# The gate layer of a four-layer graph network: another order of the products on TensorE and of the messages on ScalarE and VectorE

**Profiler page.** One profiled execution on the slowest core, in us unless ns is written; L12 is line 12 of the kernel. 1 busy time (PEld: TensorE's weight loads), 2 busy tenths in 40 slices (PEclk: granted clock), 3 DMA queues, 4 the chain that ended last, 5 costly groups with the idle time before them and its releaser, 6 DMA issues. The chain is left out here.

```text
span 4293.6 us, 99514 instructions
## 1 busy us (share of the span) xinstructions
PE 3708.7 (86%) x19291; PEld 3129.0 (73%) x19292; DVE 2947.9 (69%) x9830; ACT 1715.7 (40%) x5153; POOL 2489.4 (58%) x2661
## 2 busy tenths in 40 slices
PE   8989999889999999785777777755999999999995
PEld 7777777777777777664566566633999998999994
DVE  5444444566666666876777777776877777778787
ACT  1111111122111112773555555555555555555552
POOL 7777777357777776005777777702444444444442
PEclk9999999999999999896999999977999999999996
DMA  8888877357777776004333333402665555555551
GB/s 252 259 250 246 244 236 233 98 158 236 233 233 233 231 231 185 1 8 99 106 106 106 106 106 106 105 9 91 172 169 167 169 168 166 166 169 168 168 168 52
DMA packets 435728, 687.93 MB, mean 160 GB/s; under 512 B 73040, under 2 KB 331307, under 8 KB 435499
## 3 DMA queue, kind: packets, MB, share of 16 engines
q0 software_dynamic: 142432, 416.79, 35.7%
q1 hardware_dynamic: 247995, 227.86, 17.1%
q10 hardware_dynamic: 45072, 41.05, 2.8%
HBM read 631.33 MB, written 54.08 MB: 160 GB/s over the span
## 5 line engine op out<-in xcount | busy, mean ns | idle before, releaser
L268 POOL DMA_INDIRECT l_rows<-p_table,l_idx x626 | 597.7, 955 | 635.4 <-ACT l_idx L255 534.6
L268 POOL DMA_INDIRECT l_rows<-x_table,l_idx x672 | 636.8, 948 | 271.2 <-issue 172.7
L268 POOL DMA_INDIRECT l_rows<-h_table,l_idx x626 | 603.1, 963 | 204.5 <-issue 159.0
L275 DVE TENSOR_SCALAR l_hot<-iota,rel_t 128x128 f32<-128x128 f32 (+1 forms) x2672 | 677.5, 304 | 51.9 <-issue 44.5
L268 POOL DMA_INDIRECT l_rows<-in_x,l_idx x626 | 593.6, 948 | 194.6 <-issue 189.4
L283 DVE TENSOR_TENSOR agg<-agg,l_seg 128x257 f32 (+1 forms) x1332 | 555.9, 417 | 189.7 <-issue 132.8
L1836 PE MATMUL l_p_core<-w,l_hidT 128*128 128x256 f32 x2504 | 591.0, 379 | 0.0
L1307 PE MATMUL l_seg<-l_rows,l_hot 128*128 128x257 f32 x1344 | 389.5, 416 | 203.3 <-DVE agg L283 184.1
L1836 PEld LDWEIGHTS l_p_core<-w,l_hidT 128*128 128x128 f32 x2504 | 474.5, 189 | 62.6
L536 PE MATMUL l_prod<-we,l_attr 128*128 128x256 f32 x1878 | 461.6, 382 | 4.6 <-issue 4.6
L825 PE MATMUL l_prod<-we,l_attr 128*128 128x256 f32 x1878 | 458.2, 380 | 0.0
(11 more groups left out here) (332 smaller groups left out, 7622.0 us busy)
## 6 DMA issues: line engine op xcount, KB each, us to landing
l_attr<-in_ea SPq DMA_DIRECT2D x626, 192.0 KB, 3.6
e_table<-l_made ACTq DMA_DIRECT2D x313, 128.0 KB
l_made<-e_table SPq DMA_DIRECT2D x313, 128.0 KB
l_attr<-in_ea SPq DMA_DIRECT2D x626, 64.0 KB
l_rows<-x_table,l_idx POOLq DMA_INDIRECT x672, 2.8
l_rows<-in_x,l_idx POOLq DMA_INDIRECT x626, 3.9
l_rows<-h_table,l_idx POOLq DMA_INDIRECT x626
l_rows<-p_table,l_idx POOLq DMA_INDIRECT x626
```

The costliest lines, as they stand in the source:

```text
L268: nc.gpsimd.indirect_dma_start(rows[:, j, e, :], None, table, bass.IndirectOffsetOnAxis(idx[:, j, e:e + 1], 0)).then_inc(gathered[j], 16)
L275: last = nc.vector.tensor_scalar(hot[:, j, e, :], k.iota[:, :], col(k.rel_t, s * G + e), None, ALU.is_equal)
```

**Starting point.**

| | before |
|---|---|
| median of three runs | 4299.01 us |
| the profiled execution | 4295.35 us |
| its span | 4293.6 us |
| busy PE, PEld, DVE, ACT, POOL in the whole span | 86%, 73%, 69%, 40%, 58% |
| 3600 to 4000 us (gate layer): PE, DVE, ACT, POOL busy | 394.36, 318.71, 219.58, 194.47 us |
| granted TensorE clock there | 1.00 |
| gate layer 3300 to 3900 us: times that the message product (L1770) ran | 153 |

**Computes.**

```python
ei = jnp.concatenate([x[src], edge_attr], axis=-1)      # 80000 x (256 + 64)
core = jnp.maximum(ei @ W1 + b1, 0.0) @ W2 + b2
gate = jax.nn.sigmoid(ei @ Wg + bg)
msg = gate * core
agg = jax.ops.segment_sum(msg, dst, num_segments=x.shape[0])
out = agg + x
...
```

**Patch.** On TensorE the four transposes of a pair come together and ahead of the wait for the stacked attributes, `segment` works three pairs behind and stands between `gates` and `times_w2`. On ScalarE the high part of the message is made two pairs behind at the start of a turn, and the stack of the next pair at its end. On VectorE the turn begins with the message of two pairs ago, then one-hots and the accumulation of four pairs ago, the gate sum, the low part of the message, and the low part of the next stack. The ring of one-hots has six places and not four.

```diff
+        HOTS = 6
-        hot = tmp("l3_hot", [P, R, G, P], FP32R)
+        hot = tmp("l3_hot", [P, HOTS, G, P], FP32R)
...
                 for u, i, j in pairs(act, slots=GRING):
                     b = j % 2
-                    if not isinstance(u, int) or u + 1 < NG:
-                        stack_up(u + 1, i + (j + 1) // GRING, (j + 1) % GRING)
+                    if reached(u, 2):
+                        split_high(u - 2, (j - 2) % GRING)
                     act.wait_ge(hid_made, u + 1)
...
-                    if reached(u, 1):
-                        split_high(u - 1, (j - 1) % GRING)
+                    if not isinstance(u, int) or u + 1 < NG:
+                        stack_up(u + 1, i + (j + 1) // GRING, (j + 1) % GRING)
...
-                there = Windows(k, dve, 3)
+                there = Windows(k, dve, 4)
...
-                    if not isinstance(u, int) or u + 1 < NG:
-                        stack_low(u + 1, j + 1)
                     if reached(u, 2):
-                        split_low(u - 2, (j - 2) % GRING)
-
-                    one_hots(nc, k, u, j % R, hot, hot_ready)
+                        message(u - 2, b)
+                    one_hots(nc, k, u, j % HOTS, hot, hot_ready)
+                    if reached(u, 4):
+                        accumulate(nc, k, dve, u - 4, there(u, j), seg[b], D, summed, added)
                     dve.wait_ge(gate_made, u + 1)
                     wait(dve, gate_in, u - 1)
                     V.tensor_tensor(gsum[:, b, :, :], p_gate[b][:, :, :], rows[:, j % R, :, D:2 * D], ALU.add).then_inc(gsum_in, 1)
-                    if reached(u, 1):
-                        message(u - 1, 1 - b)
-                    if reached(u, 3):
-                        accumulate(nc, k, dve, u - 3, there(u, j), seg[1 - b], D, summed, added)
+                    if reached(u, 2):
+                        split_low(u - 2, (j - 2) % GRING)
+                    if not isinstance(u, int) or u + 1 < NG:
+                        stack_low(u + 1, j + 1)
...
-                chosen = Slots(k, pe, 2)
+                chosen = Slots(k, pe, 3)
...
                     pe.wait_ge(gathered[j % R], turn(i, j) * 16 * G + 16 * G)
-                    pe.wait_ge(stacked, u + 1)
                     wait(pe, hid_in, u - 1)
                     for c in range(DC):
-                        f = slice(c * P, (c + 1) * P)
                         for e in range(G):
-                            mm(p_hid[b][:, c, e * P:(e + 1) * P], rows[:, j % R, e, f], k.ident[:, :], is_transpose=True, start=(e == 0), stop=False)
+                            mm(p_hid[b][:, c, e * P:(e + 1) * P], rows[:, j % R, e, c * P:(c + 1) * P], k.ident[:, :], is_transpose=True,
+                               start=(c == 0 and e == 0), stop=False)
+                    pe.wait_ge(stacked, u + 1)
+                    for c in range(DC):
                         for part in (w_high, w_low):
-                            last = mm(p_hid[b][:, c, :], part[:, f], stack[:, b, :, :], start=False, stop=(part is w_low))
+                            last = mm(p_hid[b][:, c, :], part[:, c * P:(c + 1) * P], stack[:, b, :, :], start=False, stop=(c == DC - 1 and part is w_low))
...
                 for u, i, j in pairs(pe, slots=GRING):
                     hidden(u, i, j)
                     gates(u, j)
+                    if reached(u, 3):
+                        segment(u - 3, (j - 3) % GRING, chosen(u, j))
                     if reached(u, 1):
                         times_w2(u - 1, (j - 1) % 2)
-                    if reached(u, 2):
-                        segment(u - 2, (j - 2) % GRING, chosen(u, j))
```

More of the change, by code:

```diff
@@ L1751, in _ @@
                     F(gate[:, b, :, :], gsum[:, b, :, :], ACT.Sigmoid).then_inc(gate_in, 1)
-                    if reached(u, 1):
-                        split_high(u - 1, (j - 1) % GRING)
+                    if not isinstance(u, int) or u + 1 < NG:
+                        stack_up(u + 1, i + (j + 1) // GRING, (j + 1) % GRING)
+                split_high(NG - 2, NG - 2)
                 split_high(NG - 1, NG - 1)
@@ L1788, in _ @@
                     V.tensor_tensor(gsum[:, b, :, :], p_gate[b][:, :, :], rows[:, j % R, :, D:2 * D], ALU.add).then_inc(gsum_in, 1)
-                    if reached(u, 1):
-                        message(u - 1, 1 - b)
-                    if reached(u, 3):
-                        accumulate(nc, k, dve, u - 3, there(u, j), seg[1 - b], D, summed, added)
+                    if reached(u, 2):
+                        split_low(u - 2, (j - 2) % GRING)
+                    if not isinstance(u, int) or u + 1 < NG:
+                        stack_low(u + 1, j + 1)
+                message(NG - 2, (NG - 2) % 2)
                 message(NG - 1, (NG - 1) % 2)
@@ L1796, in _ @@
                 for s in range(NG, STEPS):
[L1797 to L1800, removed]
+                    one_hots(nc, k, s, s % HOTS, hot, hot_ready)
+                    accumulate(nc, k, dve, s - 4, there(s, 0), seg[s % 2], D, summed, added)
+                for s in range(STEPS - 4, STEPS):
+                    accumulate(nc, k, dve, s, there(s + 4, 0), seg[s % 2], D, summed, added)
             @block.tensor
@@ L1847, in segment @@
                         for n, part in enumerate((high, low)):
-                            last = mm(seg[b][:, 0:D], hot[:, j % R, e, :], part[:, bass.DynSlice(slot, 1), e, :].rearrange("p o f -> p (o f)"),
+                            last = mm(seg[b][:, 0:D], hot[:, j % HOTS, e, :], part[:, bass.DynSlice(slot, 1), e, :].rearrange("p o f -> p (o f)"),
                                       start=(e == 0 and n == 0), stop=(e == G - 1 and n == 1))
@@ L1854, in _ @@
                     gates(u, j)
+                    if reached(u, 3):
+                        segment(u - 3, (j - 3) % GRING, chosen(u, j))
                     if reached(u, 1):
                         times_w2(u - 1, (j - 1) % 2)
-                    if reached(u, 2):
-                        segment(u - 2, (j - 2) % GRING, chosen(u, j))
                 times_w2(NG - 1, (NG - 1) % 2)
-                for s in range(NG - 2, STEPS):
-                    segment(s, s, chosen(s + 2, 0))
+                for s in range(NG - 3, STEPS):
+                    segment(s, s, chosen(s + 3, 0))
 def nodes_gate(nc, k, sb, ps, sem):
```

**After the run.** New time over old: 1.0136, so slower.

| | before | after |
|---|---|---|
| median | 4300.1 us | 4357.2 us (4351.85 to 4364.14) |
| ratio | | 1.0136, interval 1.0121 to 1.015 |
| span of the profiled execution | 4293.6 us | 4353.5 us |

What follows compares the result with a forecast made beforehand. TensorE was taken to bound the gate layer at 3.82 us a pass; 313 passes at 0.03 us saved on switches give 9 us, with the refill unchanged, so 4290 us was expected, range 4230 to 4350.

Steps and rivals of the forecast that it cites:

- the refill after each loop turn: TensorE's refill at a turn of the gate layer's loop, about 2.6 us in 24 pairs, was to stay.
- the circle of message, one-hots, accumulation, gate sum, sigmoid and stack: VectorE and ScalarE work in the gate loop, about 3.6 us, fits under 3.8 with 0.2 us of room.
- the change leaves every instruction in place: In the gate loop the change alters only the order of instructions, so TensorE gains only the cost of switches.
- fewer switches between fp32 and fp32r: On TensorE four of six switches in a pass disappear, 0.03 us together, 313 x 0.03 = 9 us.
- the long records: TensorE's 0.47 and 0.36 us records are mostly waiting behind the product ahead, not a price of the switch.
- VectorE's own work: VectorE works 3.4 us of a gate loop pass and still waits 0.65 for ScalarE.
- The strongest way to the other side: Scatter's word read and register work behind short products starve TensorE: 0.7 us at 78 reads, 4354 us; slower 0.34.

**Why the prediction was wrong.**

The main cause of the 57 us: at each of the 11 turns of the gate layer's loop VectorE stands still, and the changed kernel both stands longer (3.1 + 1.7 + 0.7 us against 2.9) and hands the wait on to TensorE, which stood idle for 4.6 us a turn and then ran for some 5 us at 1.2 GHz. A turn cost TensorE 2.3 us before and 7.0 after. Two remedies that leave the changed order as it is show the two causes: eight idle memsets that move the loop's head in VectorE's code gave 4323.1 us, a third stack buffer made two pairs ahead gave 4332.6, and both together 4289.9, below the 4300.1 of before.

1. *That the refill after each loop turn "should stay" at about 2.6 us of TensorE* is the step that failed: it was 2.3 us before (the forecast's own means, 3.92 and 3.82 us a pair, give 2.4 and not 2.6) and 7.0 after. Two things in it were not looked at. The first is how much slack the new order leaves: the forecast compared the circle of message, one-hots, accumulation, gate sum, sigmoid and stack with the 3.8 us of a pair, and concluded that 0.2 us of room was enough. For the steady pace it was. A stall is another question: it asks how far ahead of TensorE the stalled engine's product is made. Before, the stack was VectorE's first piece in a pass and was ready 2.2 us ahead of its use (3506.34 for 3508.50); now it is the last, behind the stall and everything else, and 0.5 us ahead (3601.83 for 3602.31 in the trace after).

2. *The second is the code's place.* The forecast took it that the change leaves every instruction in place. No row of the time before shows otherwise: the kernel before happened to have its loop's first instruction, the head, just behind a certain place of VectorE's program. The change has some seven fewer instructions on VectorE ahead of the loop, so that the head fell just ahead of this place, and VectorE stalled a second time on reaching it. In another kernel the same happened 256 instructions on. That depends on the place of the code and not on the work, so it is VectorE's code that is waited for; that the first stall of a turn is of this kind too was not shown. With the order of the change kept and the head moved back, the kernel took 34 us less; with the order of before and the head moved to the bad place, 24-pair loops took 95.9 us and not 94.2.

3. *That fewer switches between fp32 and fp32r give 0.03 us a pair, 9 us in all*, did not come true as such. Away from the turns TensorE takes 3.83 us a pair before and after, within 0.002 us. Reading the long records as waiting and not as a cost of the switch was right; the 0.03 left was still too much. TensorE's order alone did give 0.23% (4291.2 us), near the forecast, but by luck: the gain came at the turns, where TensorE then waits only 0.55 us instead of 1.2.

4. *That the circle of VectorE and ScalarE fits under TensorE's pass* held. In the kernel with both remedies, where the two catch up after a turn, passes follow at 3.47 us (forecast: 3.6), under TensorE's 3.83. VectorE's own work was put too high on the way: 318.71 us busy in 400 are 3.1 us of a pair of 3.92, not 3.4, and 3.4 with 0.65 of waiting would not fit into 3.82.

5. *The strongest way to the other side* was said to be TensorE's register work for the scatter behind short products, at 4354 us. The time came out near it by chance, for another reason: with TensorE's order alone, which holds all of that work, the kernel was slightly faster, and the changed kernel shows no issue wait at the scatter.

What each of the two causes takes can't be cleanly divided, as they compound: a longer stall costs more where there is less slack, and the clock may fall on top (after the waits of 2 us that were left with the head moved it still fell in nine of eleven turns). Moving the head took 34 us off the changed kernel; in the old order a head moved to the bad place made the loop about 19 us longer. The new order of VectorE and ScalarE gained nothing that was measured: TensorE's order alone took 4291.2 us, everything with both remedies 4289.9. Whether the head's place in TensorE's or ScalarE's code matters here wasn't tried.

**What to carry to other kernels.**

In a software pipeline inside a loop, check two paces: the steady one, and what happens when an engine stands still at the loop's turn. Read the "issue" waits whose count is that of the turns, and then for each thing that this engine makes, how far ahead of its use it is made; a third buffer can be what a reordering needs to pay. Before judging an order by less than a per cent, look whether the stalls at the turn have changed with it: a few instructions more or less ahead of a loop moved this kernel by 0.8%, and a filler of a few instructions is a cheap control.

**What the runs showed of the hardware that was not expected.**

- VectorE stood still for about 3 us (2.6 to 3.6) at each turn of a loop of some 320 instructions, in all eight kernels profiled, and once more, for 1.2 to 2.3 us, if the loop's head stood five or six instructions ahead of a place that recurred after 256 (2598 and 2854 in the count above).
- What TensorE's clock did after an idle time at a turn: after 4.5 to 5.2 us (the changed kernel) it was at half in all eleven turns, for about 5 us in the one shown, and some 2 us more were lost. After 3.1 to 3.8 us (three stacks) it fell in nine of eleven turns, and after 2.0 to 2.3 us (head moved) in nine of eleven too; a wait of 3.14 us was followed by a fall and one of 3.53 was not, so the length of the wait alone did not decide. After the waits of 1.1 to 1.8 us of the kernel before, and of 0.7 to 0.9 us with both remedies, it never fell.
- Plain fp32 products, fp32 transposes and fp32r products follow one another with no measurable gap for the switch: 3.83 us for the same 25 instructions with six switches in a pair and with two.
